# Cross-attention: the probabilities-times-context product in native fp32 on eight TensorE tiles

**Profile.** One profiled execution on the slowest core, in us unless ns is written; L12 is line 12 of the kernel. 1 busy time (PEld: TensorE's weight loads), 2 busy tenths in 40 slices (PEclk: granted clock), 3 DMA queues, 4 the chain that ended last, 5 costly groups with the idle time before them and its releaser, 6 DMA issues.

```text
span 689.1 us, 12791 instructions
## 1 busy us (share of the span) xinstructions
PE 663.5 (96%) x4156; PEld 467.7 (68%) x4156; DVE 463.6 (67%) x720; ACT 520.8 (76%) x926; POOL 375.5 (54%) x291
## 2 busy tenths in 40 slices
PE   7998999999999999999999999999999999999887
PEld 7865667667766766776676677667667666766666
DVE  2538777676766767676676767767676776767860
ACT  3578887887778788777878877887887788777660
POOL 0416656555664665566466556646655664665551
PEclk9999999999999999999999999999999999999997
DMA  5103231322313132231313323231332323122331
GB/s 145 54 1 85 53 85 45 79 70 69 89 50 84 42 78 70 69 87 50 84 40 75 75 69 84 53 84 38 75 77 69 83 54 84 36 57 62 73 81 47
DMA packets 97702, 46.59 MB, mean 68 GB/s; under 512 B 21840, under 2 KB 97360, under 8 KB 97680
## 3 DMA queue, kind: packets, MB, share of 16 engines
q1 hardware_dynamic: 97104, 45.76, 27.2%
q10 hardware_dynamic: 576, 0.53, 0.3%
HBM read 16.52 MB, written 4.19 MB: 30 GB/s over the span
## 4 chain that ended last, share of the span: by engine, by line
PE 86%; ACT 5%; DVE 4%; issue 2%; DMA 2%; SPq 0%; POOLq 0%; POOL 0%; ACTq 0%; DVEq 0%
PE ps_s L799 17%; PE ps_r L875 14%; PE ps_r L693 10%; PE ps_r L851 8%; PE ps_r L694 8%; PE ps_r L695 8%; PE ps_o L693 5%; PE ps_o L695 5%; PE ps_o L694 5%; ACT h_t L452 2%; DVE ct_lo L587 2%; DVE p_lo L636 1%; DMA c_in<-in_ctx 1%; ACT ct_hi L443 1%; PE ps_r L700 1%
## 5 line engine op out<-in xcount | busy, mean ns | idle before, releaser
L413 POOL TENSOR_TENSOR p_sb<-p_sb,rowinv 128x1024 f32<-128x1024 f32 x64 | 121.7, 1902 | 230.0 <-DVE rowinv L658 230.0
L426 POOL TENSOR_TENSOR u_sb<-u_all,u_sb 96x512 fp32r<-96x512 f32 x128 | 162.0, 1286 | 25.9 <-ACT u_all L482 25.7
L459 ACT ACTIVATE g_sb<-ps_r 128x512 f32<-128x512 f32 x240 | 142.7, 600 | 40.0 <-PE ps_r L695 33.7
L474 ACT ACTIVATE u_sb<-ps_r 96x512 fp32r<-96x512 f32 x256 | 132.7, 593 | 20.4 <-PE ps_r L875 20.3
L799 PE MATMUL ps_s<-g_sb,h_t 128*64 128x512 f32 x512 | 124.0, 605 | 0.4 <-ACT h_t L452 0.4
L467 ACT ACTIVATE p_hi<-ps_r 128x512 fp32r<-128x512 f32 x128 | 69.6, 595 | 72.5 <-PE ps_r L851 72.5
L693 PE MATMUL ps_o<-u_sb,b_hi 128*128 128x256 f32 (+1 forms) x396 | 122.1, 308 | 0.8 <-DMA u_sb<-u_sb 0.8
L636 DVE TENSOR_TENSOR p_lo<-ps_r,p_hi 128x512 fp32r<-128x512 f32 x128 | 82.2, 685 | 58.5 <-ACT p_hi L467 58.5
L695 PE MATMUL ps_o<-u_sb,b_lo 128*128 128x256 f32 (+1 forms) x396 | 112.8, 285 | 0.0
L694 PE MATMUL ps_o<-u_sb,b_hi 128*128 128x256 f32 (+1 forms) x396 | 112.6, 284 | 0.0
L643 DVE TENSOR_TENSOR u_sb<-ps_r,u_sb 96x512 fp32r<-96x512 f32 x128 | 82.0, 680 | 42.6 <-ACT u_sb L474 42.4
(11 more groups left out here) (84 smaller groups left out, 912.3 us busy)
## 6 DMA issues: line engine op xcount, KB each, us to landing
u_sb<-u_sb SPq DMA_DIRECT2D x192, 128.0 KB, 2.4
c_in<-in_ctx SPq DMA_DIRECT2D x32, 192.0 KB, 3.4
x_in<-in_x SPq DMA_DIRECT2D x16, 256.0 KB, 3.0
x_res<-in_x SPq DMA_DIRECT2D x32, 128.0 KB, 2.5
out_x<-x_res SPq DMA_DIRECT2D x32, 128.0 KB, 2.4
g_sb<-in_L_xattn_Wq ACTq DMA_DIRECT2D x1, 512.0 KB, 5.5
g_sb<-in_L_xattn_Wo SPq DMA_DIRECT2D x1, 512.0 KB, 10.1
g_sb<-in_L_xattn_Wk SPq DMA_DIRECT2D x1, 384.0 KB, 5.0
```

The source lines that it names most:

```text
L413: nc.gpsimd.tensor_tensor(probs[:, :, :], probs[:, :, :], rowinv[:, :].unsqueeze(2).to_broadcast([P128, HEADS, NK]), ALU.mult).then_inc(p_ ...
L426: nc.gpsimd.tensor_tensor(u_chunk(u_lo, p, c), u_all[n][:, :].rearrange("p (h q) -> p h q", q=NQ), u_chunk(u_hi, p, c).bitcast(F32), ALU.s ...
L459: nc.scalar.activation(g_sb[(p // GP + 1) % 2][:, HSTEP * (p % GP) + i, :], g_bank(i, step_like(it, p)), ACT.Copy).then_inc(g_out, 1)
L474: nc.scalar.activation(u_chunk(u_hi, p, c), u_bank(c), ACT.Copy).then_inc(u_hi_done, 1)
```

**Starting point.**

| What | Value |
|---|---|
| Time, median of three | 685.62 us (685.58 to 689.63) |
| Profiled execution, its own time | 691.06 us |
| Its span | 689.1 us |
| TensorE busy (matmul) | 663.5 us, 96% |
| ScalarE, VectorE, GpSimd busy | 520.8, 463.6, 375.5 us |
| Granted TensorE clock | 0.993 of full speed |
| DMA | 46.59 MB, of it 192 issues of 128 KB that move thirds of U |

**Reference program.**

```python
h = _layernorm(x, gamma, beta)
Q = (h @ Wq).reshape(B, NQ, 16, 64)
K = (context @ Wk).reshape(B, NC, 16, 64)
V = (context @ Wv).reshape(B, NC, 16, 64)
attn = jnp.einsum('bihd,bjhd->bhij', Q, K)
attn = jax.nn.softmax(attn, axis=-1) * 64 ** -0.5
vals = jnp.einsum('bhij,bjhd->bihd', attn, V).reshape(B, NQ, 1024)
return x + vals @ Wo + bo
```

**Change tried.** U is formed from the fp32 context and the fp32 transposed probabilities directly, with no high and low parts of either. The 96 rows are cut into three column tiles of 32, and the two parities of heads into two row tiles of 64. Twelve heads are mains (six per parity, 384 columns); the other four are riders, and each third of a rider goes to the fourth column tile, partitions 96 to 127, under the main heads. That place is where the DMA put it, so the DMA is gone. ScalarE evicts the first half of the transposed probabilities and VectorE the second. The high and low parts of U, now 128 by 384 per chunk, are made by the same engines as before. The context is loaded a second time, to both row halves, for U. `B` is laid out to match.

```diff
-        c_hh = [sb(f"c_hh{i}", [P128, GSEQ, DC], F32R) for i in range(2)]
-        c_ll = [sb(f"c_ll{i}", [P128, GSEQ, DC], F32R) for i in range(2)]
+        c_u = [sb(f"c_u{i}", [P128, GSEQ, DC]) for i in range(2)]
...
-        p_hi = sb("p_hi", [P128, HP, P128], F32R)
-        p_lo = sb("p_lo", [P128, HP, P128], F32R)
+        p_t = sb("p_t", [P128, HP, P128])
...
         def u_chunk(u, p, c):
 
             tok = p % 2 * P128 + c // 2 * 64
-            return u[(p - 2) // 2 % 2][0:DC, c % 2:HEADS:2, tok:tok + 64]
+            return u[(p - 2) // 2 % 2][:, MAINS * (c % 2):MAINS * (c % 2) + MAINS, tok:tok + 64]
 
         def u_bank(c):
-            return ps_r[0:DC, U_BANK[c], :].rearrange("p (h q) -> p h q", q=NQ)
+            return ps_r[:, U_BANK[c], 0:QUARTER].rearrange("p (h q) -> p h q", q=NQ)
+
+        def rider_third(c, j):
+
+            return ps_r[DC:P128, U_BANK[c], 0:QUARTER].rearrange("p (r j q) -> p r j q", j=3, q=NQ)[:, :, j, :]
...
-            def move_thirds(p):
-
-                t = (p - 3) % 2
-                v = u_sb[(p - 3) // 2 % 2][:, :, :, t * P128:(t + 1) * P128].bitcast(F32)
-                v = v.rearrange("p a (q j) t -> p (a q) j t", j=4)
-                for j in range(3):
-                    sp.dma_start(v[DC:P128, :, j, :],
-                                 v[THIRD * j:THIRD * (j + 1), :, 3, :]).then_inc(u_moved[t], 16)
...
-            def softmax_high(it, p, half):
+            def probs_first_half(it, p):
 
                 if has_u(step_like(it, p)):
-                    wait(act, pt_done, it, p, lambda P: u_count(P, 2) + half + 1)
-                    nc.scalar.activation(pt_half(p_hi, half), ps_r[:, T_BANK[half], :], ACT.Copy
-                                         ).then_inc(pt_hi_done, 1)
+                    wait(act, pt_done, it, p, lambda P: u_count(P, 2) + 1)
+                    nc.scalar.activation(pt_half(0), ps_r[:, T_BANK[0], :], ACT.Copy).then_inc(pt_act, 1)
...
-            def softmax_low(it, p, half):
+            def probs_second_half(it, p):
 
                 if has_u(step_like(it, p)):
-                    wait(dve, pt_hi_done, it, p, lambda P: u_count(P, 2) + half + 1)
-                    nc.vector.tensor_tensor(pt_half(p_lo, half), ps_r[:, T_BANK[half], :],
-                                            pt_half(p_hi, half).bitcast(F32), ALU.subtract).then_inc(pt_lo_done, 1)
+                    wait(dve, pt_done, it, p, lambda P: u_count(P, 2) + 2)
+                    for c in range(CHUNKS):
+                        wait(dve, u_done[c], it, p, lambda P: 4 * u_count(P, 1))
+                    nc.vector.tensor_copy(pt_half(1), ps_r[:, T_BANK[1], :]).then_inc(pt_dve, 1)
...
                 if s == 0:
                     if p % GP == 2:
-                        wait(pe, c_ll_done, it, p, lambda P: P // GP + 1)
-                    wait(pe, pt_lo_done, it, p, lambda P: u_count(P + 1, 2))
+                        wait(pe, c_u_in[g], it, p, lambda P: 32 * (P // (2 * GP) + 1))
+                    wait(pe, pt_act, it, p, lambda P: u_count(P + 1, 1))
+                    wait(pe, pt_dve, it, p, lambda P: u_count(P + 1, 1))
...
-                for keys_part, probs, first, final in ((c_hh, p_hi, True, False), (c_hh, p_lo, False, False),
-                                                       (c_ll, p_hi, False, True)):
+
+                pe.sem_inc(u_begun, 1)
+                for par in range(2):
+                    c, rows = 2 * s + par, slice(64 * par, 64 * par + 64)
+                    for j in range(3):
+                        third = slice(THIRD * j, THIRD * j + THIRD)
+                        nc.tensor.matmul(ps_r[third, U_BANK[c], 0:QUARTER], c_u[g][rows, seq, third],
+                                         p_t[rows, 0:MAINS, 64 * s:64 * s + 64], start=True, stop=True
+                                         ).then_inc(u_done[c], 1)
+                for j in range(3):
                     for par in range(2):
-                        rows = slice(64 * par, 64 * par + 64)
-                        last = nc.tensor.matmul(ps_r[0:DC, U_BANK[2 * s + par], :], keys_part[g][rows, seq, :],
-                                                probs[rows, :, 64 * s:64 * s + 64], start=first, stop=final)
-                        if final:
-                            last.then_inc(u_done, 1)
+                        c, rows = 2 * s + par, slice(64 * par, 64 * par + 64)
+                        last = nc.tensor.matmul(rider_third(c, j), c_u[g][rows, seq, THIRD * j:THIRD * j + THIRD],
+                                                p_t[rows, MAINS:HP, 64 * s:64 * s + 64], start=True, stop=True)
+                        if j == 2:
+                            last.then_inc(u_done[c], 1)
...
-                                         u_hi[buf][:, 4 * q + j, tok], u_lo[buf][:, 4 * q + j, tok],
+                                         u_hi[buf][:, 3 * q + j, tok], u_lo[buf][:, 3 * q + j, tok],
...
-                    for t in range(2):
-                        wait(pe, u_moved[t], it, p, lambda P: 16 * 3 * ((P - 5) // 2 + 1))
+                    wait(pe, u_lo_dve, it, p, lambda P: u_count(2 * ((P - 5) // 2) + 4, DVE_CHUNKS))
+                    wait(pe, u_lo_pool, it, p, lambda P: u_count(2 * ((P - 5) // 2) + 4, CHUNKS - DVE_CHUNKS))
```

More of the change, by code:

```diff
@@ L62 @@
 HSTEP = HEADS // GP
+MAINS = 6
 QUADS = HEADS // 4
 THIRD = DC // 3
+QUARTER = MAINS * NQ
 CHUNKS = 4
@@ L83, in has_norm @@
     return P % GP == 2 and P // GP + 2 < GROUPS
-def has_twice(P):
-    return P % GP == 2 and P // GP + 1 < GROUPS
 def has_c(P):
@@ L153, in xattn_kernel @@
         g_sb = [sb(f"g_sb{i}", [P128, HEADS, GTOK]) for i in range(2)]
-        u_sb = [sb(f"u_sb{i}", [P128, 2, HEADS, DTOK], F32R) for i in range(2)]
-        u_all = [sb(f"u_all{i}", [DC, BANK]) for i in range(2)]
+        u_sb = [sb(f"u_sb{i}", [P128, 2, 2 * MAINS, DTOK], F32R) for i in range(2)]
+        u_all = [sb(f"u_all{i}", [P128, QUARTER]) for i in range(2)]
         a_hi = sb("a_hi", [DC, HEADS, DQ], F32R)
@@ L159, in xattn_kernel @@
         b_lo = sb("b_lo", [P128, QUADS, 3, DQ], F32R)
-        c_in = sb("c_in", [P128, GSEQ, DC])
-        c_hh = [sb(f"c_hh{i}", [P128, GSEQ, DC], F32R) for i in range(2)]
-        c_ll = [sb(f"c_ll{i}", [P128, GSEQ, DC], F32R) for i in range(2)]
+        c_in = sb("c_in", [NK, GSEQ, DC])
+        c_u = [sb(f"c_u{i}", [P128, GSEQ, DC]) for i in range(2)]
         ct_hi = sb("ct_hi", [DC, GTOK], F32R)
@@ L196, in xattn_kernel @@
         u_hi, u_lo = ([u[:, part, :, :] for u in u_sb] for part in range(2))
-        b_fourth = [u[1][0:DC, 3:HEADS:4, P128:2 * P128] for u in (u_hi, u_lo)]
+        b_fourth = [u[1][0:DC, 8:12, P128:2 * P128] for u in (u_hi, u_lo)]
         ct_first = [u[0][0:DC, 0:2, :].rearrange("p h t -> p (h t)") for u in (u_hi, u_lo)]
@@ L210, in xattn_kernel @@
         x_res_in = [sem(f"x_res_in{i}") for i in range(2)]
+        u_begun = sem("u_begun")
+        c_u_in = [sem(f"c_u_in{i}") for i in range(2)]
         o_stored = [sem(f"o_stored{i}") for i in range(2)]
-        u_moved = [sem(f"u_moved{i}") for i in range(2)]
         b_moved = sem("b_moved")
@@ L223, in xattn_kernel @@
         g_done, g_out, fill_done, fill_out = sem("g_done"), sem("g_out"), sem("fill_done"), sem("fill_out")
-        pt_done, pt_hi_done, pt_lo_done = sem("pt_done"), sem("pt_hi_done"), sem("pt_lo_done")
+        pt_done, pt_act, pt_dve = sem("pt_done"), sem("pt_act"), sem("pt_dve")
         xt_done, xt_out = sem("xt_done"), sem("xt_out")
         ct_done, ct_hi_done, ct_lo_done = sem("ct_done"), sem("ct_hi_done"), sem("ct_lo_done")
-        c_hh_done, c_ll_done = sem("c_hh_done"), sem("c_ll_done")
-        u_done, u_hi_done, u_all_done, u_lo_dve, u_lo_pool = (
-            sem(n) for n in ("u_done", "u_hi_done", "u_all_done", "u_lo_dve", "u_lo_pool"))
+        u_done = [sem(f"u_done{c}") for c in range(CHUNKS)]
+        u_hi_done, u_all_done, u_lo_dve, u_lo_pool = (
+            sem(n) for n in ("u_hi_done", "u_all_done", "u_lo_dve", "u_lo_pool"))
         last_done, o_t_done, rows_done, out_done = (
@@ L277, in b_parts @@
         def b_parts(j, b, fourth):
[L279 to L282, removed]
+            flat, par = b[:, :, :, :].rearrange("p q j d -> p (q j) d"), j // 2
+            if j % 2 == 0:
+                return [(flat[0:DC, MAINS * par:MAINS * par + 4, :], b_bank)]
+            return [(flat[0:DC, MAINS * par + 4:MAINS * par + 6, :], b_bank[:, 0:2, :]),
+                    (fourth[:, 2 * par:2 * par + 2, :], b_bank[:, 2:4, :])]
         def two_heads(bank):
@@ L293, in second_fill, with pt_half @@
             return two_heads(ps_r[:, 4 - 4 * (n % 2), :])
-        def pt_half(p, half):
-            return p[:, 4 * half:4 * half + 4, :].rearrange("p c q -> p (c q)")
+        def pt_half(half):
+            return p_t[:, 4 * half:4 * half + 4, :].rearrange("p c q -> p (c q)")
         def u_chunk(u, p, c):
             tok = p % 2 * P128 + c // 2 * 64
```

(80 more changed lines are left out.)

**Outcome.** The kernel now needs 0.64% more time.

The kernel takes 691.91 us after the change (median of 14 runs, 689.61 to 696.24), against 689.77 us for the kernel before in the same comparison. The ratio is 1.0064, with a 95% interval of 1.0037 to 1.0091: a little slower, by 4.4 us of 690 (2.6 to 6.3 us by the interval). The two medians alone differ by only 2.1 us, so the direction is clear and the size is not known closely. The profiled execution took 690.87 us, its span is 688.9 us.

A forecast was written before the change was run, and what follows sets the result against it. The prediction took TensorE to bound the kernel, busy for 663.5 us of 689.1 us. Its sum was 685.6 + 15 (U) - 6.5 (waits), about 694 us, 8 times in 10 between 676 and 713 us.

The forecast's parts named there:

- streaming gains nothing: In U on TensorE: streaming on eight tiles at best 1.40 us a step, near the 1.56 us of now, without start-up.
- U ends between 1.6 and 2.0 us: U per step on TensorE: likeliest 1.8 us against 1.56 us before; 0.24 us more in 64 steps is 15 us.
- a rate from the scores: For U's streaming: a 512-column score instruction holds its tile at most 0.94 us, so 384 columns take at most 0.70 us.
- start-up costs the rest: In U on TensorE: issue and filling add an estimated 0.2 to 0.6 us per step to the streaming.
- the place of the riders behind the mains: In U: riders stand behind six mains, a reason given for start-up; no separate size.
- the number of instructions, 24 in place of 12: In U, per step: 24 instructions replace 12, a reason given for start-up; no separate size.
- The moved thirds cost TensorE only 0.8 us of waiting: TensorE's wait for the DMA of thirds in the kernel before: 0.8 us in all.
- 6 to 7 us back from waits: TensorE's waits at U (4.0 us) and part of the 10.9 us at the transposes come back; 6.5 us in the sum.
- U's wait of 4.0 us: At U on TensorE in the kernel before: 4.0 us of waiting, mostly for p_lo, comes back.
- The share of the transposes' wait that was to come from a lighter ScalarE: At TensorE's transposes: part of 10.9 us comes back, 6.8 us of it behind h_t, as ScalarE loses a 0.6 us eviction per step.

**Why the prediction was right in the outcome and wrong in two of its terms.**

**The main cause of the measured outcome** is U, the product of the transposed context and the probabilities, on TensorE: 1.74 us a step in place of 1.56 us, 0.18 us more in each step of an engine that is busy for 97% of the span, about 10 us. A longer program adds 2.9 us at the turns of the loop. Savings pay part of it back: 4.7 us behind the last scores, 1.5 us in the last four steps, and perhaps 1.6 us ahead of the first scores, which no run shows by itself. These sum to 5 us slower (9.9 + 2.9 - 4.7 - 1.5 - 1.6); measured were 4.4 us (ratio 1.0064, 1.0037 to 1.0091).

**That streaming gains nothing and U ends between 1.6 and 2.0 us was right; 1.8 us was a little too much.** The prediction took a rate from the scores, allowed eight tiles at once, and added 0.2 to 0.6 us for start-up and issue. A step has two sequences; each has six main instructions of 384 columns, on six tiles, and six riders of 128 columns, on the other two. In the first sequence all eight tiles start within 0.05 us and the sequence takes 0.67 us; so fp32 on eight tiles does run in parallel. Of tiles in general the Trainium skill says, in "TensorEngine Tiling (Array Packing)", Key Properties, that different tiles can load weights and multiply at the same time. The trace agrees with it.

**That start-up costs the rest was right, but of the two reasons given only one held.** The prediction named the place of the riders behind the mains, and the number of instructions, 24 in place of 12. The place was not it: the first sequence has the same order and is even, and with two riders put ahead of the second sequence's mains U took 1.73 us. The number was. In the second sequence five instructions start on time, the sixth 0.19 to 0.22 us later, the riders 0.04 us apart after it, and the sequence takes 1.07 us. With the riders moved ahead, and with the separate semaphore instruction between the sequences moved into the first, the late instruction was the same in the count, the eighteenth of U, 0.89 us behind the first each time. With the scores put between the two sequences the second was as even as the first. Without the riders, with half the instructions, U took 1.44 us. Matmuls keep their order, says the Trainium skill in "TensorE: Matmul & The Clock Gate", Step-by-step: what each phase is for; the trace agrees, as no rider of the second sequence started ahead of its late sixth main. What limits how many instructions wait ready no run here shows; it stays open.

**The term that failed: "The moved thirds cost TensorE only 0.8 us of waiting".** The thirds are the parts of U that the kernel before moved by DMA into partitions 96 to 127. The 0.8 us was the wait that the profile puts down to that DMA. With the DMA alone left out, the kernel before was faster by a ratio of 0.9922 (0.989 to 0.9954), 5.4 us, with every step of the loop as long as before; its trace shows 3.8 us of that behind the last scores (29.5 us in place of 33.3). The cost stood behind the last U: 5.7 us from GpSimd's last subtraction to the product, partly filled with the work of the pair before, then the wait, and then a granted clock of 1.2 GHz for most of the last product (0.21 us a matmul, not 0.11, in 24 of 36). Without the DMA the clock stayed at full speed there. A wait's own row does not hold what follows from it.

**The other term that failed: 6 to 7 us back from waits.** U's wait of 4.0 us fell to 0.3 us, as said. The share of the transposes' wait that was to come from a lighter ScalarE did not come: 6.8 us for h_t before and after, although ScalarE lost 74 us of work. The whole wait at the transposes fell only from 10.9 to 10.2 us, so that the two rows give back some 4.4 us.

**What was missed:** the longer loop. The steps behind its five turns took 11.07 to 11.62 us where 10.73 us is usual, with 4.4 us of "issue" waits at the instruction that begins the turn, and the instruction queue moved 65 packets, not 14. Without the riders in the loop the excess was gone, and the queue moved 19 packets.

So 694 us was forecast and 691.91 us measured, with the kernel before at 685.62 us when the forecast was made and 689.77 us in the comparison: a forecast of 1.2% slower, and a measurement of 0.6%. The direction was right. The size was half of the forecast, and the outcome fell into "within 1%", which had a chance of 0.28, not into "slower by over 1%", which had 0.50. That the two times lie 2 us apart is partly luck. U came out 5 us cheaper than forecast and the DMA's removal saved 4 to 5 us that were not in the sum; against them stand 2 us less from waits and 3 us at the turns of the loop, and the kernel before itself was 4 us slower in the comparison.

**What to carry to other kernels.**

Work that is split over more and smaller tiles can fill the array and still lose on the supply of instructions: count the instructions between two points where TensorE is busy with long ones, and look in the trace at whether the tiles of the second group start together. Taking 56 to 74 us of busy time off each of the three other engines made no step of the loop shorter here; the largest wait for them, 6.8 us for ScalarE's h_t, stayed as it was. Price a DMA where its wait ends last, often at the end of the kernel, and add what TensorE's clock does after that wait.

**What the runs showed of the hardware.**

- Eight fp32 tiles of 64 rows by 32 columns started 6 to 7 ns apart and streamed together at the rate per column of the scores, which use two tiles at a time: 0.32 us for each of two records of 384 columns, against 0.43 us for a record of 512. Riders of 128 columns followed each other on one tile every 0.11 us.
- In three kernels with different orders of U, the eighteenth of its 24 instructions started 0.89 us behind the first, 0.2 us late; behind it, rider matmuls (two records each) started 0.04 us apart.
- A loop of 8 steps paid 0.3 to 0.9 us at each of its five turns in a kernel of 6460 matmul records, and nothing in kernels of 4156 and 5308.
- TensorE's granted clock stood at 1.00, TensorE waited 0.84 us for a DMA, and then the clock fell to 0.50 (1.2 GHz): 0.21 us a matmul instead of 0.11. With the DMA left out it stayed at 1.00 there.
